# A graph-attention layer on one core: a carry row in the prefix sums, a third graph in flight, and a start ahead of the adjacency

## The diff under test

- Sums are made over nine tiles. A tile has 127 new sorted rows and, in row 0, a carry: the running total of the tile before. ScalarE writes it there with a copy of one row (`cr`), and the triangular matrices are altered so that this row counts for every output. So `preC` is gone, two more `preT` come in, and all 128 rows of a tile are stored. A split point has to be turned into a tile and a row (`ridx`, four more small VectorE steps).
- The sums use two PSUM banks in turn where they used three, and six output buffers where they had four; h (`hrow`) has four buffers where it had eight, and the key goes in by a step on GpSimd (`keyc`).
- Alpha, beta and the key row are no longer spread by TensorE: one transpose each for alpha and beta together and for the keys, a copy, a store to DRAM and a load back that puts the row on all partitions (`abt`, `abc`, `abd`, `abl`; `srow`, `src`, `srd`, `srl`).
- Steps reach up to three places behind the newest graph, and the order lists of all engines are new; the residual is loaded straight into `post` and added tile by tile; the second layer and its transposes share a bank; the layer norm works in `act2`, which is stored.
- Ahead of graph 0 only the first layer's weights are loaded. The other weights, the key vectors, the adjacency and its transposes are done among graph 0's steps.

```diff
+KP = 127
+NK = 9
+NP = 2 * NK
+LEAP = 2
...
     "PE": """
...
+        mlp2:1:2 h:6:1 tr:3:2 h:7:1 res:0:2 h2:0:2 h2:1:2 mlp2:2:2 mlp2:3:2 tr:4:2 xt:0:0 res:1:2 tr:5:2 h2:2:2
+        mlp2:4:2 mlp2:5:2 tr:6:2 h2:3:2 res:2:2 tr:7:2 h2:4:2 mlp2:6:2 mlp2:7:2 h2:5:2 preT:0:1 res:3:2 h2:6:2
+        h2:7:2 preT:1:1 preT:2:1 den:0:1 preT:3:1 lspr:0:2 preT:4:1 srow:0:2 preT:5:1 preT:6:1 mlp1:0:0 preT:7:1
+        preT:8:1 mlp1:1:0 preT:9:1 preT:10:1 preT:11:1 preT:12:1 preT:13:1 preT:14:1 preT:15:1 preT:16:1 preT:17:1
+        mlp1:2:0 mlp1:3:0 abt:0:2 xt:1:0 h:0:0 mlp1:4:0 h:1:0 mlp1:5:0 mlp1:6:0 mlp1:7:0 krow:0:0 h:2:0 krow:1:0
+        tr:0:1 frow:0:0 h:3:0 turn:0:0 att2:0:2 att2:1:2 att2:2:2 att2:3:2 att2:4:2 att2:5:2 att2:6:2 att2:7:2 h:4:0
+        att2:8:2 att2:9:2 att2:10:2 att2:11:2 tr:1:1 att2:12:2 h:5:0 att2:13:2 att2:14:2 att2:15:2 mlp2:0:1 tr:2:1
         """,
     "ACT": """
...
+        eee:2:2 act2n:0:2 hrow:7:1 low:6:2 scale:1:3 relu2:2:2 relu2:3:2 h2c:0:2 act2n:1:2 low:7:2 ee:3:2 eee:3:2
+        relu2:4:2 relu2:5:2 h2c:1:2 act2n:2:2 xthi:0:0 ekeys:0:1 relu2:6:2 relu2:7:2 h2c:2:2 sev:0:1 act2n:3:2
+        cr:0:1 h2c:3:2 sev:1:1 cr:1:1 cr:2:1 denc:0:1 sev:2:1 cr:3:1 sev:3:1 sev:4:1 cr:4:1 src:0:2 cr:5:1 sev:5:1
+        sev:6:1 cr:6:1 bexp:0:1 relu:0:0 sev:7:1 cr:7:1 cr:8:1 sev:8:1 relu:1:0 cr:9:1 sev:9:1 sev:10:1 cr:10:1
+        sev:11:1 cr:11:1 sev:12:1 cr:12:1 sev:13:1 cr:13:1 sev:14:1 cr:14:1 sev:15:1 cr:15:1 sev:16:1 sev:17:1
...
-                    elif kind in ("preT", "preC"):
+                    elif kind == "preT":
                         k, m = tile_sum(n)
-                        acc = ps[:, 4 + n % 3, :]
-                        if kind == "preT":
-                            wait(pe, step_ready, T(16, n + 1, ahead))
-                            if n >= 3:
-                                wait(pe, sums_read, T(16, n - 2, ahead))
-                            pe.matmul(acc, steps[:, n % 4, :], h_sorted[:, k, 0:H], start=True, stop=(n < 2))\
-                              .then_inc(tri_done, 1)
-                        else:
-                            wait(pe, sums_read, T(16, n - 1, ahead))
-                            edge = P - 1 if m else 0
-                            pe.matmul(acc, ident[:, edge:edge + 1].to_broadcast([P, P]), s_out[:, (n - 2) % 4, :],
-                                      start=False, stop=True).then_inc(rest_done, 1)
+                        wait(pe, step_ready, T(NP, n + 1, ahead))
+                        if n >= 2:
+                            wait(pe, sums_read, T(NP, n - 1, ahead))
+                            wait(pe, carry_put, T(NP - 2, n - 1, ahead))
+                        pe.matmul(ps[:, 4 + n % 2, :], steps[:, n % 3, :], h_sorted[:, k, 0:H], start=True, stop=True)\
+                          .then_inc(tri_done, 1)
...
                     elif kind == "srow":
                         wait(pe, pos_ready, T(1, 1, ahead))
-                        for t in range(NT):
-                            last = pe.matmul(ps[:, 2 + t // TH, block_of(t % TH)],
-                                             key_pos[:, t:t + 1].to_broadcast([P, P]), ident[:], start=True, stop=True)
-                        last.then_inc(seen_row_done, 1)
-                    elif kind in ("aspr", "bspr"):
+                        pe.transpose(ps[0:NT, 2, 0:P], key_pos[:], ident[:]).then_inc(seen_row_done, 1)
+                    elif kind == "abt":
                         wait(pe, cols_ready, T(1, 1, ahead))
-                        col, bank, done = ((alpha_col, 2, alpha_done) if kind == "aspr" else (beta_col, 0, beta_done))
-                        if kind == "bspr" and here(b, ahead + 1):
-                            wait(pe, f_row_ready, T(1, 1, ahead + 1))
-                        for t in range(NT):
-                            last = pe.matmul(ps[:, bank + t // TH, block_of(t % TH)],
-                                             col[:, t:t + 1].to_broadcast([P, P]), ident[:], start=True, stop=True)
-                        last.then_inc(done, 1)
+                        pe.transpose(ps[0:2 * NT, 2, 0:P], ab_cols[:], ident[:]).then_inc(ab_done, 1)
...
                     elif kind == "sev":
-                        if n < 2:
-                            wait(act, tri_done, T(16, n + 1, ahead))
-                        else:
-                            wait(act, rest_done, T(14, n - 1, ahead))
-                        wait(act, s_stored[n % 4], T(64, 16 * (n // 4), ahead))
-                        act.activation(s_out[:, n % 4, :], ps[:, 4 + n % 3, :], ACT.Copy).then_inc(sums_read, 1)
+                        wait(act, tri_done, T(NP, n + 1, ahead))
+                        wait(act, s_stored[n % 6], T(48, 16 * (n // 6), ahead))
+                        act.activation(s_out[:, n % 6, :], ps[:, 4 + n % 2, :], ACT.Copy).then_inc(sums_read, 1)
+                    elif kind == "cr":
+                        k, _ = tile_sum(n + 2)
+                        wait(act, tri_done, T(NP, 9 if n == 7 else n + 1, ahead))
+                        act.activation(h_sorted[0:1, k, 0:H], ps[0:1, 4 + n % 2, :], ACT.Copy).then_inc(carry_put, 1)
...
+                    elif kind == "abl":
+                        hold(ab_stored, T(16, 16, ahead))
+                        hold(p_top, T(16, 0, ahead))
+                        sp.dma_start(alpha_beta[:], row_dram[0:2, :].rearrange("(o s) n -> o (s n)", o=1)
+                                     .to_broadcast([P, 2 * N])).then_inc(ab_loaded, 16)
...
+            sp.dma_start(w1_stage[:], w1.rearrange("(k p) f -> p k f", p=P)).then_inc(w1_loaded, 16)
...
                         sp.dma_start(x_in[:], x_v[g, n]).then_inc(x_loaded[n], 16)
+                        if first(b, ahead):
+                            (load_wf, load_rest)[n]()
...
                         last.then_inc(h_done, 1)
+                        if n == NT - 1 and first(b, ahead):
+                            sum_w2()
+                            turn_adj()
```

More of the change, by code:

```diff
@@ L67 @@
[L67 to L70, removed]
+        v:2:2 comb:5:2 add:2:3 ranki:1:1 v:3:2 add:3:3 var:1:3 comb:6:2 max:4:2 shift:1:3 max:5:2 top:0:1 v:4:2
@@ L234, in build @@
         act1_f = sb("act1_f", [2, BANK], F32, 4)
+        area = sb.end
         got = sb("got", [4, 2 * H], F32, 4)
[L236 to L239, removed]
+        seen_junk = sb("seen_junk", [N], U8, 1)
+        seen_row = sb("seen_row", [N], F32, 4)
+        act2_t = sb("act2_t", [KO, 2, 2 * P], F32, 4)
         act2 = sb("act2", [NT, O], F32, 4)
         h2 = sb("h2", [NT, O + 4], F32, 4)
-        alpha = sb("alpha", [N], F32, 4)
-        beta = sb("beta", [N], F32, 4)
+        alpha_beta = sb("alpha_beta", [2, N], F32, 4)
+        over.end = area
+        adj_in = over("adj_in", [NT, N], I32, 4)
+        over.end = area
+        adj_f = over("adj_f", [NT, N], F32, 4)
+        w1_stage = over("w1_stage", [KI, H], F32, 4)
+        wf_stage = over("wf_stage", [KH, H], F32, 4)
+        assert over.end <= sb.end
+        rows_out = sb("rows_out", [P], F32, 4)
         p = sb("p", [RING, BANK], F32, 4)
@@ L337, in here, with first @@
             return not isinstance(b, int) or 0 <= b + ahead < NB
+        def first(b, ahead):
+            return isinstance(b, int) and b + ahead == 0
         def wait(eng, signal, value):
@@ L521, in iteration @@
                             wait(pool, split_ready, T(1, 1, ahead))
-                            for i in range(4):
-                                wait(pool, s_stored[i], T(64, 64, ahead))
-                        wait(pool, r_ready, T(8, n - 3, ahead))
+                            if first(b, ahead):
+                                pool.wait_ge(adj_turned, 16)
+                            for i in range(6):
+                                wait(pool, s_stored[i], T(48, 48, ahead))
+                        wait(pool, tr_done, T(8, n - 3, ahead))
                         pool.sem_inc(waited_pool)
@@ L575, in iteration @@
                         f = n % 4
+                        if n == 0 and first(b, ahead):
+                            pe.wait_ge(w1_ready, 1)
                         if f == 0:
@@ L587, in iteration @@
                     elif kind == "krow":
+                        if n == 0 and first(b, ahead):
+                            pe.wait_ge(v1_ready, 1)
                         if n == 0:
@@ L597, in iteration @@
                     elif kind == "frow":
+                        if first(b, ahead):
+                            pe.wait_ge(pair_ready, 1)
                         wait(pe, key_rows_read, T(2, 2, ahead))
@@ L610, in iteration @@
                     elif kind == "h":
+                        if n == 0 and first(b, ahead):
+                            pe.wait_ge(wf_ready, 1)
                         wait(pe, act1_ready, T(8, 8 if n >= 4 else 4, ahead))
-                        if n >= 3:
-                            wait(pe, hrow_ready, T(8, n - 2, ahead))
+                        if n >= 2:
```

(102 more changed lines are left out.)

557 lines of the change are left out of this document (281 added, 276 removed).

## The computation

```python
def _gat(inp, adj_mask, W, a):
    h = jnp.matmul(inp, W)
    F_ = h.shape[-1]
    f1 = jnp.matmul(h, a[:F_, 0])
    f2 = jnp.matmul(h, a[F_:, 0])
    e = jax.nn.leaky_relu(f1[:, :, None] + f2[:, None, :], ALPHA)
    if adj_mask is not None:
        e = jnp.where(adj_mask[None, :, :] > 0, e, NEG_INF)
    att = jax.nn.softmax(e, axis=2)
    h_prime = jnp.einsum('bij,bjf->bif', att, h)
    return jax.nn.elu(h_prime)

out = relu(x @ mlp1_w + mlp1_b)            # 256 -> 512
residual = out
out = _gat(relu(out), None, W_fc, a_fc)    # 512 -> 512, no mask
out = elu(out) + residual
out = relu(out @ mlp2_w + mlp2_b)          # 512 -> 256
residual = out
out = _gat(relu(out), adj, W_hand, a_hand) # 256 -> 256, masked
out = elu(out) + residual
result = layernorm(x + relu(out))
```

## The kernel as it stood

| | |
|---|---|
| Time, median of 3 runs | 2353.56 us (2348.65 to 2354.92) |
| Profiled execution | 2360.72 us, span 2359.0 us |
| Busy: PE, DVE, ACT, POOL | 2160.9, 1400.0, 1343.1, 606.8 us |
| PE weight loads (beside matmuls) | 1619.9 us |
| Mean granted TensorE clock | 0.948 |
| PE share of the chain that ended last | 75% |

### Profiler output for the unedited kernel

The page is one execution under the profiler, slowest core; times in us unless marked ns, Lnnn a source line. Parts: engine busy times, 40 slices in busy tenths (PEclk is TensorE's granted clock), DMA queues, the critical chain, the costliest instruction groups (busy, mean ns, idle before and its releaser), DMA issues.

```text
span 2359.0 us, 32149 instructions
## 1 busy us (share of the span) xinstructions
PE 2160.9 (92%) x9456; PEld 1619.9 (69%) x9456; DVE 1400.0 (59%) x2799; ACT 1343.1 (57%) x2172; POOL 606.8 (26%) x799
## 2 busy tenths in 40 slices
PE   4779999898999999999999999999999998999865
PEld 3548677685867768686776858677685867768554
DVE  5327465574756657475665847557584755747455
ACT  1345575646556564656656565665656666465643
POOL 1131403224041331404133140413314041331400
PEclk6889999999999999999999999999999999999987
DMA  4261534525254362525436152543615354261521
GB/s 156 92 204 51 185 122 146 180 95 184 92 177 147 127 198 85 179 98 183 147 124 201 69 181 106 183 152 114 205 69 180 110 174 165 103 214 59 182 72 45
DMA packets 210684, 327.61 MB, mean 139 GB/s; under 512 B 35603, under 2 KB 118291, under 8 KB 210581
## 3 DMA queue, kind: packets, MB, share of 16 engines
q1 hardware_dynamic: 177812, 225.69, 29.3%
q0 software_dynamic: 32768, 100.88, 12.7%
HBM read 175.31 MB, written 151.20 MB: 138 GB/s over the span
## 4 chain that ended last, share of the span: by engine, by line
PE 75%; DMA 12%; issue 4%; DVE 4%; ACT 3%; SPq 1%; POOL 1%; POOLq 0%; ACTq 0%; DVEq 0%
PE ps L713 12%; PE ps L640 10%; PE ps L645 8%; PE ps L662 7%; PE ps L619 5%; PE ps L621 5%; PE ps L620 5%; PE ps L673 4%; DMA got<-sums,split_i 3%; DMA resid<-act_rows 3%; PE ps L703 3%; PE ps L653 2%; DMA sums<-s_out 2%; DMA out_dram<-y 2%; PE ps L582 2%
## 5 line engine op out<-in xcount | busy, mean ns | idle before, releaser
L713 PE MATMUL ps<-h,p 128*128 128x259 f32 x2048 | 463.5, 384 | 6.9 <-ACT p L844 5.0
L713 PEld LDWEIGHTS ps<-h,p 128*128 128x128 f32 x2048 | 389.5, 191 | 84.6 <-issue 23.9
L490 POOL DMA_INDIRECT sorted_rows<-hrow,rank_i x128 | 154.5, 1207 | 939.0 <-DVE rank_i L989 815.7
L1059 DVE SCALAR_TENSOR_TENSOR p<-alpha,key_rest,beta 128x512 f32<-128x512 f32 x256 | 189.0, 749 | 249.5 <-PE ps L713 212.4
L640 PE MATMUL ps<-h_sorted,steps 128*128 128x512 f32 x512 | 253.8, 605 | 13.1 <-POOL steps L508 13.0
L796 ACT ACTIVATE s_out<-ps 128x512 f32<-128x512 f32 x256 | 152.0, 594 | 162.3 <-PE ps L645 153.8
L662 PE MATMUL ps<-post,w_sb 128*128 128x256 f32 x1024 | 234.0, 382 | 1.3 <-DVE post L1019 1.3
L662 PEld LDWEIGHTS ps<-post,w_sb 128*128 128x128 f32 x1024 | 194.9, 191 | 31.4 <-DVE post L1019 4.6
L645 PE MATMUL ps<-s_out,ident 128*128 128x512 f32 x448 | 215.6, 592 | 0.0
L508 POOL TENSOR_SCALAR steps<-tri,e_key 128x128 f32<-128x128 f32 x256 | 110.0, 437 | 400.2 <-PE ps L640 211.5
L619 PE MATMUL ps<-wf_hi,act_hi 128*128 128x512 f32 x512 | 205.9, 402 | 0.0
(11 more groups left out here) (144 smaller groups left out, 3784.0 us busy)
## 6 DMA issues: line engine op xcount, KB each, us to landing
sums<-s_out SPq DMA_DIRECT2D x256, 256.0 KB, 3.1
h_sorted<-sorted_rows SPq DMA_DIRECT2D x64, 513.0 KB, 5.7
act_rows<-act_f SPq DMA_DIRECT2D x128, 256.0 KB, 2.0
resid<-act_rows SPq DMA_DIRECT2D x64, 512.0 KB, 5.7
x_in<-x_dram SPq DMA_DIRECT2D x32, 512.0 KB, 5.2
y<-x_dram SPq DMA_DIRECT2D x32, 512.0 KB, 4.4
out_dram<-y SPq DMA_DIRECT2D x32, 512.0 KB, 5.6
adj_in<-adj_dram SPq DMA_DIRECT2D x8, 512.0 KB, 3.3
```

Source lines behind the costliest of these rows:

```text
L713: last = pe.matmul(ps[:, q, 0:H2 + 1], p[:, n % RING, block_of(q)], h2[:, j, 0:H2 + 1], start=(j == 0), stop=(j == NT - 1))
L1059: dve.scalar_tensor_tensor(p[:, n % RING, :], alpha[:, nodes(h)], key_rest[:, j:j + 1], beta[:, nodes(h)], ALU.add, ALU.max).then_inc(p_to ...
```

## Timing with the edit

The kernel needs nearly the same time, 0.46% more.

The changed kernel takes 2364.98 us (median of 13 runs, 2355.53 to 2371.95) against 2354.31 us for the kernel before (13 runs): ratio 1.0046, 95% interval 1.0032 to 1.0061. It is slower by about half a per cent, where 2150 us were forecast. The profiled execution is the quickest of them: its span is 2353.8 us, 5.2 us less than the 2359.0 us of before. The traces can therefore show why the forecast gain of some 200 us did not come, and not the last 11 us.

A forecast was written before the change was run, and what follows sets the result against it. TensorE was taken to bound the steady state. From 2353.6 us, 296 us of TensorE work and 30 us at the start came off and 130 us of scan waits were added: 2157, stated as 2150 us, range 2040 to 2260 us.

The forecast's parts named there:

- The -296 us: TensorE over sixteen graphs: 311.9 us of correction and spread matmuls removed, less added triangular tiles and small transposes, net about -296 us.
- The +130 us: Scan: TensorE waits for ScalarE's evacuations and carry-row copies, 8 us of hole per graph, 130 us in all.
- TensorE bounds the steady state: Middle graphs: TensorE busy 132.84 of 138.00 us, so work removed shortens each graph unless something else makes it wait.
- The forecast priced a scan tile at 0.50 us: Scan: 32 matmuls added per graph at 253.8/512 = 0.50 us, about 16 us; 18 tiles per graph take 9 us.
- the scan becomes a chain through ScalarE: Scan: 34 ScalarE copies take 20 us per graph against 9 us of TensorE scan matmuls, leaving 8 us of hole.
- the trips of alpha, beta and the key row through DRAM would be hidden: Each graph: the third graph in flight should hide these new round trips; nothing was counted for them.
- the earlier start saves 30 us: Graph 0: first transposes, before at 44.83 us, wait only for x and first weights, saving an estimated 30 us.
- the strongest way to a slower kernel: Carry chain and DRAM trips in ordered queues: over 21 us more TensorE wait per graph, near 2370 us; slower 0.06.

## Looking back

### Why the prediction was wrong

The forecast was 2150 us; the kernel takes 2365 us, 0.5% more than before.

**The cause of the outcome.** TensorE's work no longer set the pace alone (its share of the chain that ended last fell from 75% to 51%), and the largest cause that a run isolates is a conflict that the change made between VectorE and GpSimd. The change took the row of keys out of PSUM and put it into SBUF. VectorE's pass over it, eight instructions of 1.2 to 1.5 us per graph, then has both operands in SBUF, and while it runs GpSimd's steps for the scan take 0.99 us in place of 0.39 us and the issue of its gathers 1.91 in place of 1.03 us. The scan waits for these steps. With the same late row read from PSUM instead, and nothing taken off, the kernel takes 2276.0 us: 89 us back. The Trainium skill, page SBUF — State Buffer, section "Who interferes with whom", says that a VectorE instruction with two SBUF inputs contends with a GpSimd instruction that reads SBUF. The steps agree with it (549 ns in the mean with the row in SBUF, 376 ns with it in PSUM). For `tensor_tensor` the same section infers that the making of DMA descriptors is left alone; the issue of the denominators' gathers, which are indirect DMAs, was not left alone here, since it fell from 1289 to 1013 ns in the mean with that one operand in PSUM.

**The steps that failed.** The forecast's sum was 2353.6 - 296 - 30 + 130 = 2157 us. Two of its steps failed:

- The -296 us, that TensorE's busy time falls by what the removed matmuls took, was the term furthest off: it fell by 131.3 us. These 165 us are most of the 197 us by which the profiled execution (2353.8 us) missed 2157 us.
- The +130 us, that the scan waits for ScalarE's copies of the carry row, had the wrong cause. TensorE's idle time did rise by 126.1 us, near the +130 and -30 of the forecast, but that is luck. Without the copies and the waits on them the kernel takes 2365.6 us, the time that it takes with them. GpSimd's steps end the waits, and the forecast had no term for GpSimd.

**Point by point.**

- That TensorE bounds the steady state, and that work taken off it shortens the graph unless something else makes it wait. This was right for the kernel before (132.84 of 138.00 us busy), and the reservation came to bear. But a graph took 138.9 us after and 138.4 us before: TensorE is busy 7.7 us less of it, and idle 8.2 us more.
- Where the 165 us of busy time went. The forecast priced a scan tile at 0.50 us, which is one row of the trace; a tile is two rows, 0.99 us, so the 32 added tiles cost 31.7 us and not 16 (and the 18 of a graph 17.8 us and not 9), and the new transposes 8.9 us more. Most of the rest is matmuls that became longer, which the forecast took as fixed: all 288 scan tiles took 341.8 us, 56 us more than at 0.99 us each, the three matmuls of h 647.8 us in place of 610.0 (205.9 + 201.9 + 202.2), the second attention's 488.8 in place of 463.5 us. For the scan tiles the trace shows a reason: after 2.2 us without a matmul, in a wait for GpSimd's step, the granted clock fell to 0.50, and a tile took 2.07 us in place of 1.13 us. With the row in PSUM the clock stays at 1.00 through this scan, and the tiles take 297.4 us in all. So the conflict costs waits and clock together. Why h and the second attention take longer isn't shown.
- That the scan becomes a chain through ScalarE. The conflict did not merely hide this: with the row in PSUM, TensorE's scan waits for ScalarE's copies 13.6 us in all (6.9 + 6.7), a tenth of the 130 us.
- That the trips of alpha, beta and the key row through DRAM would be hidden. The trip of the key row itself was nearly hidden: dropping it as well brought 2267.4 us against 2276.0 us. What wasn't hidden is where its data ended up. The trip of alpha and beta was not tested.
- That the earlier start saves 30 us. Graph 0 is 21.6 us ahead, and graph 3 86.7 us. But the end behind the last graph's row of f is 75.5 us longer, so the start and the end together gain little. Attention over the adjacency now runs two places behind the newest graph in all its steps, which leaves more behind the last one; no run separates this from the other changes of the lists.
- That the strongest way to a slower kernel is the carry chain and the trips in strictly ordered queues, with over 21 us of new waits per graph. The loss had the size of that rival (2370 us), but not its mechanism: TensorE's idle time grew by 8 us per graph and not by 21, and the rest of the loss is work that did not get less.

**What stays open.** At 2276 us, without the conflict, some 120 us of the forecast gain are still missing. They are not waits: in that run TensorE is idle 256.3 us, less than the 298 us of the forecast (198.1 + 130 - 30), and busy 2019.2 us in place of 1865 us (2160.9 - 296). Of this the row's spread, put back beside the trip, is 31.2 us, and h takes 662.9 us, still more than in the changed kernel. How the rest divides between the order of the lists and the clock was not tested. How much of the pace TensorE's work still sets stays open too: 225 us of matmuls added to the scan cost 39 us, but some 100 us of them fell into waits and the others got some 81 us shorter at a higher clock. Nor was the last half per cent, by which the median is slower, separated.

### What to carry to other kernels

When data moves from PSUM to SBUF, look at what GpSimd does at the same time: here a VectorE instruction with both operands in SBUF made its steps and gathers about twice as long, and neither engine looks busy (VectorE 60%, GpSimd 31% of the span). Before work taken off a full engine is counted as a gain, see engine by engine what would end the wait then, and whether the work that stays keeps its duration: here waits brought the lower clock with them. And look at the time per graph: here the first graphs came sooner and the end took longer, while a graph took 138.4 and then 138.9 us.

### What the runs showed of the hardware

VectorE itself hardly suffers: its pass takes 1306 ns in the mean with both operands in SBUF and 1222 ns with one in PSUM, while GpSimd's steps beside it take up to 1443 ns, where they take 364 ns at best, and the gathers' issue up to 2007 ns, where it takes 947 ns. These four extremes stand here, for the changed kernel, in the answers for the two lines (minimum, median and maximum of an instruction in ns):

```profile
L560 POOL TENSOR_SCALAR steps<-tri,e_key x288: 364/375/1443, 98.9 to 2178.0; 128x128 f32<-128x128 f32 x144
```

```profile
L568 POOL DMA_INDIRECT den_got<-den,split_row x128: 947/1038/2007, 110.5 to 2176.1; - x128
```

The kernel before has such steps too, with its key row in PSUM. One of 1.30 us lies at 1086.26 us, beside VectorE instructions of the second attention that read two SBUF tiles, and its answer for the line reads:

```profile
L508 POOL TENSOR_SCALAR steps<-tri,e_key x256: 361/371/1308, 113.6 to 2218.5; 128x128 f32<-128x128 f32 x128
```

There the scan's matmuls waited for a step only once. With the late row read from PSUM in the changed kernel the longest step is 399 ns.
